# Graph attention on eight cores: the half sum moved ahead of the next first scores in each step

## The chip, the cores and the metric

The kernel runs on all 8 cores of one Trainium2 chip. Each core does one of the eight graphs, with the same program and no traffic between the cores. The time of a run is the device time of the slowest core in microseconds (us). TensorE is written PE in the rows, VectorE DVE, ScalarE ACT, GpSimd POOL and SyncE SP.

## The reference

One graph has 1500 nodes with 64 features. With `x` the nodes, `adj` a symmetric 0/1 matrix with a unit diagonal, 4 heads of width 16, and `h = relu(layernorm(x))`:

```python
f_self  = h @ attention_kernel[head]          # 1500 x 16
f_other = (h @ attention_kernel_2[head]).T    # 16 x 1500
scores  = f_self @ f_other                    # 1500 x 1500, per head
masked  = leaky_relu(adj * scores, 0.2) / 4 + where(adj == 0, -1e9, 0)
attn    = softmax(masked) * (adj != 0)
out     = x + relu(attn @ (h @ kernel[head]) + bias)   # heads side by side
```

## The kernel before

The score matrix is worked on in its transposed form. The 1500 columns are cut into 3 chunks of 500 (`CHUNKS`, `CN`), the 1500 rows into 12 tiles of 125 (`TILES`, `P`). A unit is one tile in one chunk, and there are 36 of them. A unit has four heads, taken in two pairs, so the main loop has 72 **steps** (`STEPS`), 24 to a chunk. Even steps do a unit's first pair, odd steps its second.

One step `i` passes through three engines:

- TensorE, `first_scores(i)`: two matmuls, one per head of the pair, write four times the scores (`self_4k`) into one of three PSUM slots (`score_ps`, `SLOTS = 3`). It waits until ScalarE has read the slot's previous content, the exponentials of step `i - 3` (`exp_made`).
- VectorE, `relu_mask(i)` (L615): one instruction over the slot, `max(.., 0) + mask`, in place. It waits for the first scores.
- TensorE, `second_scores(i)`: two matmuls add the plain scores (`self_k`) to the same slot, which makes of four times relu plus once the score the leaky relu up to a scale. It waits for `relu_mask(i)` (`relu_v`).
- ScalarE, `exps(i)` (L490): one exponential over the slot into `probs` in SBUF (a ring of 6 steps).
- TensorE, `sum_half(u, half)`: the weighted sum over the nodes of unit `u`, for one half (250) of the 500 columns and all four heads, added up in PSUM (`acc_ps`) over the 12 tiles of a chunk. It is done two steps behind: step `i` does half `i % 2` of unit `(i - 2) // 2`. Half 0, in even steps, waits for the unit's second exponential, that of step `i - 1`; half 1, in odd steps, waits for nothing new.

Each engine runs its own instructions in the order in which they are written; semaphores are the only tie between engines. The order on TensorE is set by the loop over `i` at L857. After the work of some steps it also does preparations (`PREP_AT`: projections and transposes for chunks 1 and 2 behind steps 0, 2, 4, 6 and 10, a check on the size of the scores behind 60 and 63), and behind steps 26 and 50 `turn_acc`, which transposes the finished chunk. At steps 26 and 50 the half sum opens a new chunk in `acc_ps`, and so it waits until ScalarE has copied the old one away (`read_acc`, L503, behind the exponential of step 25 or 49). SyncE's loads of the adjacency wait for the masks that GpSimd makes, and neither of them waits for TensorE's order.

Of the kernel before, what the change touches and what calls it, by code (L numbers as in the profile page):

```python
# [66 lines left out]
def gat_program(nc, x, adj_t, adj, w, bias, out):  # L67
# [8 lines left out]
    with ctx:  # L76
# [652 lines left out]
        def _(pe):  # L729
# [35 lines left out]
            def turn_acc(c):  # L765
                pe.wait_ge(acc_read, c + 1)
                prep_free(pe, ("turn", c))
                for j in range(JT):
                    late = c == CHUNKS - 1 and j >= JT // 2
                    if late:  # L770
                        pe.wait_ge(acc_read, CHUNKS + 1)
                    ins = nc.tensor.transpose((turned_late if late else turned)[:, j, :], acc_sb[:, tile(j)], ident[:, :])  # L772
                    if j == JT - 1 or c == CHUNKS - 1 and j == JT // 2 - 1:
                        ins.then_inc(prep_made, 1)

            def prepare(use):
                prep_free(pe, use)
                if use[0] == "hT":
                    make_hT(use[1])
                elif use[0] == "proj":  # L780
                    pe.wait_ge(hT_made, use[1] + 1)
                    make_proj(use[1], PLAIN, prep_ps).then_inc(prep_made, 1)
                elif use[0] == "feats":
                    make_feats(use[1], prep_ps).then_inc(prep_made, 1)
                elif use[0] == "norm":
                    make_norm()
                else:
                    turn_top()

            def scores(i, moving, first):  # L790
                c, m, pr = step(i)
                for hh in range(2):
                    ins = mm(score_ps[0:P, i % SLOTS, hh, 0:CN], other_k[rows(hh), m // JT, pr, tile(m % JT)],  # L793
                             moving[rows(hh), c, pr, :], start=first, stop=not first, skip_group_check=True)
                return ins

            def first_scores(i):
                c, m, pr = step(i)
                if i >= SLOTS:
                    pe.wait_ge(exp_made, i - SLOTS + 1)  # L800
                if i < PAIRS:
                    pe.wait_ge(stacked, 2 * i + 2)
                    pe.wait_ge(times_4, i + 1)
                elif i == SLOTS - 1:

                    pe.wait_ge(feats_made, 1)
                elif pr == 0 and c == 0 and m % JT == 0:
                    pe.wait_ge(spread_in[m // JT - 1][OTHER], 16 * 4)
                elif pr == 0 and c and m == 0:
                    pe.wait_ge(spread_in[c - 1][SELF], 16 * 4)  # L810
                    pe.wait_ge(times_4_late, c)
                scores(i, self_4k, True).then_inc(first_s, 1)

            def second_scores(i):
                pe.wait_ge(relu_v, i + 1)
                scores(i, self_k, False).then_inc(second_s, 1)

            def sum_half(u, half):

                c, m = divmod(u, TILES)  # L820
                if u == UNITS - 1:

                    pe.wait_ge(exp_made, STEPS + half)
                if half == 0:
                    pe.wait_ge(exp_made, PAIRS * (u + 1))
                    if m == 0 and c:
                        pe.wait_ge(acc_read, c)
                    if m % JT == 0 and c == 0:
                        pe.wait_ge(feats_made, m // JT + 1)
                part = slice(HALF * half, HALF * half + HALF)  # L830
                for h in range(H):
                    pr, hh = divmod(h, 2)
                    ins = mm(acc_ps[32 * h:32 * h + OC, part], feats[:, m, h, :],  # L833
                             probs[:, (PAIRS * u + pr) % RING, hh, part], start=m == 0 and half == 0,
                             stop=m == TILES - 1, skip_group_check=True)
                ins.then_inc(summed, 1)
# [20 lines left out]
            for i in range(STEPS + 2):  # L857
                if i < STEPS:
                    second_scores(i)
                if i + 2 < STEPS:  # L860
                    first_scores(i + 2)
                if i >= 2:
                    sum_half((i - 2) // 2, i % 2)
                if i in PREP_AT:
                    prepare(PREP_AT[i])
                if i % CHUNK_STEPS == TURN_LAG and CHUNK_STEPS <= i < STEPS:
                    turn_acc(i // CHUNK_STEPS - 1)
# [85 lines left out]
```

## Time and profile before

| | |
|---|---|
| median of 3 runs | 120.39 us (120.35, 120.39, 121.78) |
| profiled execution, its own time | 119.6 us |
| its span, first to last instruction of the slowest core | 117.6 us |
| spans of the eight cores | 117.4 to 117.6 us |
| mean granted TensorE clock, by core | 0.990 to 0.998 |
| busy, share of the span | PE 93%, DVE 85%, ACT 69%, POOL 43% |
| the chain that ended last | PE 82%, ACT 6%, DVE 4%, DMA 2% |

The profiled execution is one run, with the recorder on; 2.0 us of its time lie outside the span. A busy share is the time in which at least one instruction of the engine is open. TensorE's instructions overlap, so 93% does not say that it could not take in more. The chain is followed back from the last instruction to whatever released it.

### The profile page before, as it was taken

Reading aid. Unit: us, or ns where it says so; the run is one execution under the profiler, and the core shown is the slowest. Engines: PE = TensorE matmul, PEld = TensorE weight load, DVE = VectorE, ACT = ScalarE, POOL = GpSimd, SP = SyncE. Lnnn points to the kernel's source line nnn. Section 1 sums busy time; section 2 is a strip of 40 time slices with the busy share of each in tenths; the row PEclk is TensorE's granted clock in tenths of the full one; section 3 lists DMA queues with packets and bytes.
Section 4 is the critical chain, followed back from the end, with each engine's and each line's share of the span. In section 5 each row is a group of like instructions: output and inputs, shape, how many; then the busy total and the mean of one; then the engine's idle time right before and its main releaser. Section 6 shows DMA issues by size and latency. Waiting matters only on the chain.

```text
span 117.6 us, 2448 instructions; the slowest of 8 cores (117.4 to 117.6 us)
## 1 busy us (share of the span) xinstructions
PE 109.1 (93%) x954; PEld 40.7 (35%) x954; DVE 100.0 (85%) x116; ACT 81.1 (69%) x90; POOL 50.3 (43%) x79
## 2 busy tenths in 40 slices
PE   5999997999999999999999999999999999999920
PEld 2334532225353333334333333333333332333210
DVE  5869998967969999997999999999799997999150
ACT  4014457885868788886878888788688866788620
POOL 6662999347430999898999500000052000000000
PEclk9999999999999999999999999999999999999998
DMA  3899931338679958127000000000000000020002
GB/s 62 185 178 348 365 114 46 90 76 289 202 229 310 297 215 297 60 33 321 0 0 6 0 0 0 6 0 0 0 0 6 0 0 0 6 89 0 3 8 56
DMA packets 4098, 11.45 MB, mean 97 GB/s; under 512 B 690, under 2 KB 2866, under 8 KB 4082
## 3 DMA queue, kind: packets, MB, share of 16 engines
q1 hardware_dynamic: 4082, 11.24, 31.1%
q8 instruction: 9, 0.15, 0.5%
q14 instruction: 7, 0.06, 0.2%
HBM read 9.82 MB, written 0.39 MB: 87 GB/s over the span
## 4 chain that ended last, share of the span: by engine, by line
PE 82%; ACT 6%; DVE 4%; DMA 2%; issue 1%; POOL 1%; ACTq 0%
PE score_ps L793 36%; PE acc_ps L833 33%; PE score_ps L743 3%; ACT probs L490 3%; DMA x_sb<-x 2%; PE prep_ps L743 2%; PE prep_ps L747 2%; ACT acc_sb L503 2%; PE prep_ps L772 1%; PE prep_ps L739 1%; POOL rstd L367 1%; PE prep_ps L759 1%; ACT hT L464 1%; ACT high L467 1%; PE score_ps L854 1%
## 5 line engine op out<-in xcount | busy, mean ns | idle before, releaser
L615 DVE SCALAR_TENSOR_TENSOR score_ps<-score_ps,mask 125x1000 f32<-125x1000 f32 x72 | 84.4, 1206 | 5.0 <-PE score_ps L793 2.4
L490 ACT ACTIVATE probs<-score_ps 125x1000 f32<-125x1000 f32 (+1 forms) x73 | 72.1, 992 | 15.5 <-PE score_ps L793 12.3
L833 PE MATMUL acc_ps<-probs,feats 125*32 125x250 f32 x576 | 45.1, 386 | 0.7 <-ACT acc_sb L503 0.5
L793 PE MATMUL score_ps<-self_k,other_k 64*125 64x500 f16 x144 | 30.5, 421 | 0.0
L793 PE MATMUL score_ps<-self_4k,other_k 64*125 64x500 f16 x144 | 28.9, 398 | 1.0 <-ACT probs L490 0.8
L388 POOL TENSOR_SCALAR mask<-adj_f 125x500 bf16<-125x500 f32 x36 | 21.7, 625 | 9.1 <-DMA adj_f<-adj_t 8.5
L793 PEld LDWEIGHTS score_ps<-self_k,other_k 64*125 64x125 f16 x144 | 9.5, 129 | 27.3 <-issue 14.2
L833 PEld LDWEIGHTS acc_ps<-probs,feats 125*32 125x32 f32 x576 | 11.5, 108 | 18.1 <-issue 17.0
L793 PEld LDWEIGHTS score_ps<-self_4k,other_k 64*125 64x125 f16 x144 | 9.5, 129 | 12.9 <-ACT probs L490 10.1
L427 POOL TENSOR_TENSOR res<-res,bias_bc 125x256 f32<-125x256 f32 x2 | 1.5, 730 | 19.8 <-DVE res L634 19.8
L464 ACT ACTIVATE hT<-prep_ps 64x500 f32<-64x500 f32 x3 | 1.7, 581 | 8.6 <-PE prep_ps L739 8.6
L841 PE MATMUL score_ps<-warm 128*128 128x500 bf16 x14 | 6.0, 622 | 1.2 <-DVE warm L657 1.2
L378 POOL TENSOR_SCALAR self_4k<-self_k 128x1000 f16<-128x1000 f16 x2 | 5.4, 2722 | 3.7 <-DMA self_k<-low 3.6
L411 POOL TENSOR_TENSOR norm_sq<-clipped 128x500 bf16<-128x500 f16 x6 | 6.1, 1021 | 0.5
L367 POOL TENSOR_TENSOR rstd<-var_e,half_neg 125x4 f32<-125x4 f32 x3 | 3.4, 1140 | 3.1 <-DVE var_e L564 3.1
L629 DVE RECIPROCAL rec<-prep_ps 125x16 f32<-125x16 f32 (+1 forms) x3 | 0.7, 241 | 4.1 <-PE prep_ps L772 4.1
L408 POOL TENSOR_SCALAR clipped<-high 128x500 f16<-128x500 f16 x6 | 3.6, 604 | 0.5
L467 ACT ACTIVATE high<-score_ps 128x500 f16<-128x500 f32 x4 | 2.3, 587 | 2.0 <-PE score_ps L743 2.0
L743 PE MATMUL score_ps<-hT,w_scaled 128*128 128x500 f32 x8 | 3.6, 591 | 0.0
L841 PEld LDWEIGHTS score_ps<-warm 128*128 128x128 bf16 x14 | 1.9, 146 | 4.4 <-issue 3.2
L607 DVE TENSOR_TENSOR low<-prep_ps,high 128x500 f16<-128x500 f32 x2 | 1.4, 679 | 1.6 <-ACT high L467 1.6
L503 ACT ACTIVATE acc_sb<-acc_ps,tiny 128x500 f32<-128x500 f32 (+1 forms) x4 | 2.2, 569 | 0.8 <-PE acc_ps L833 0.8
(73 smaller groups left out, 50.7 us busy)
## 6 DMA issues: line engine op xcount, KB each, us to landing
adj_f<-adj_t SPq DMA_DIRECT2D x8, 1000.0 KB, 8.9
adj_f<-adj_t SPq DMA_DIRECT2D x4, 250.0 KB, 6.9
x_sb<-x SPq DMA_DIRECT2D x1, 256.0 KB, 5.0
out<-res SPq DMA_DIRECT2D x2, 128.0 KB, 1.8
other_k<-high SPq DMA_DIRECT2D x4, 62.5 KB, 3.8
other_k<-low SPq DMA_DIRECT2D x4, 62.5 KB, 3.8
self_k<-high SPq DMA_DIRECT2D x4, 62.5 KB, 2.9
self_k<-low SPq DMA_DIRECT2D x4, 62.5 KB, 2.4
```

What stands on the lines that cost most here:

```text
L367: nc.gpsimd.tensor_tensor(rstd[:, t], var_e[:, t], half_neg[:, t], ALU.pow).then_inc(ln_g, 1)
L378: nc.gpsimd.tensor_scalar(self_4k[:, k, :, :], self_k[:, k, :, :], 4.0, None, ALU.mult)\
L388: nc.gpsimd.tensor_scalar(mask[:, u, :], adj_f[0:P, g % ADJ_RING, CN * m:CN * m + CN], -1.0, MASK, ALU.add, ALU.mult).then_inc(mask_made, 1)
L408: nc.gpsimd.tensor_scalar(clipped[:, :], high[:, n, :], CLIP, -CLIP, ALU.min, ALU.max)\
L411: nc.gpsimd.tensor_tensor(norm_sq[:, n, :], clipped[:, :], clipped[:, :], ALU.mult)\
L490: nc.scalar.activation(probs[:, i % RING, :, part], score_ps[0:P, i % SLOTS, :, part], ACT.Exp, scale=EXP_SCALE).then_inc(exp_made, 1)
L503: nc.scalar.activation(acc_sb[:, part], acc_ps[:, part], ACT.Identity, bias=tiny[:, :])\
L615: nc.vector.scalar_tensor_tensor(bank, bank, 0.0, mask[:, i // PAIRS, :].unsqueeze(1).to_broadcast([P, 2, CN]), ALU.max, ALU.add).then_inc ...
L743: return mm(bank[:, 0:CN], w_scaled[:, first:first + 128], hT[:, cols(k)], start=True, stop=True)
L793: ins = mm(score_ps[0:P, i % SLOTS, hh, 0:CN], other_k[rows(hh), m // JT, pr, tile(m % JT)], moving[rows(hh), c, pr, :], start=first, stop ...
L833: ins = mm(acc_ps[32 * h:32 * h + OC, part], feats[:, m, h, :], probs[:, (PAIRS * u + pr) % RING, hh, part], start=m == 0 and half == 0, s ...
L841: mm(score_ps[:, SLOTS - 1, 1, 0:CN], warm[:, 0:128], warm[:, :], start=True, stop=True)
```

## The change

In each step of the loop the call of `sum_half` stands ahead of the call of `first_scores`, where it stood behind it. The same instructions are issued, with the same semaphores and counts.

```diff
             for i in range(STEPS + 2):
                 if i < STEPS:
                     second_scores(i)
+                if i >= 2:
+                    sum_half((i - 2) // 2, i % 2)
                 if i + 2 < STEPS:
                     first_scores(i + 2)
-                if i >= 2:
-                    sum_half((i - 2) // 2, i % 2)
                 if i in PREP_AT:
                     prepare(PREP_AT[i])
```

TensorE in an odd and the next even step, before. L793 with `self_k` is a second score, with `self_4k` a first score for two steps on, L833 the half sum; a row stands for one or several matmuls, and the brackets name the semaphores that it waits for.

```order
L793 MATMUL score_ps<-self_k,other_k 125x500 [waits relu_v]
L793 MATMUL score_ps<-self_k,other_k 125x500
L793 MATMUL score_ps<-self_4k,other_k 125x500 [waits exp_made]
L793 MATMUL score_ps<-self_4k,other_k 125x500
L833 MATMUL acc_ps<-probs,feats 32x250 x4
L793 MATMUL score_ps<-self_k,other_k 125x500 [waits relu_v]
L793 MATMUL score_ps<-self_k,other_k 125x500
L793 MATMUL score_ps<-self_4k,other_k 125x500 [waits exp_made]
L793 MATMUL score_ps<-self_4k,other_k 125x500
L833 MATMUL acc_ps<-probs,feats 32x250 [waits exp_made]
L833 MATMUL acc_ps<-probs,feats 32x250 x3
```

The same two steps with the change:

```order
L793 MATMUL score_ps<-self_k,other_k 125x500 [waits relu_v]
L793 MATMUL score_ps<-self_k,other_k 125x500
L833 MATMUL acc_ps<-probs,feats 32x250 x4
L793 MATMUL score_ps<-self_4k,other_k 125x500 [waits exp_made]
L793 MATMUL score_ps<-self_4k,other_k 125x500
L793 MATMUL score_ps<-self_k,other_k 125x500 [waits relu_v]
L793 MATMUL score_ps<-self_k,other_k 125x500
L833 MATMUL acc_ps<-probs,feats 32x250 [waits exp_made]
L833 MATMUL acc_ps<-probs,feats 32x250 x3
L793 MATMUL score_ps<-self_4k,other_k 125x500 [waits exp_made]
L793 MATMUL score_ps<-self_4k,other_k 125x500
```

Between a second score and the half sum there is no first score any more; in the even step both waits on `exp_made`, which want the same exponential, now have the half sum in front.

TensorE at step 26, where a chunk is turned (L772 is the transposes), before:

```order
L793 MATMUL score_ps<-self_k,other_k 125x500 [waits relu_v]
L793 MATMUL score_ps<-self_k,other_k 125x500
L793 MATMUL score_ps<-self_4k,other_k 125x500 [waits exp_made]
L793 MATMUL score_ps<-self_4k,other_k 125x500
L833 MATMUL acc_ps<-probs,feats 32x250 [waits acc_read,exp_made]
L833 MATMUL acc_ps<-probs,feats 32x250 x3
L772 MATMUL prep_ps<-ident,acc_sb 125x128 [waits feats_made,acc_read]
L772 MATMUL prep_ps<-ident,acc_sb 125x128 x3
```

And with the change:

```order
L793 MATMUL score_ps<-self_k,other_k 125x500 [waits relu_v]
L793 MATMUL score_ps<-self_k,other_k 125x500
L833 MATMUL acc_ps<-probs,feats 32x250 [waits acc_read,exp_made]
L833 MATMUL acc_ps<-probs,feats 32x250 x3
L793 MATMUL score_ps<-self_4k,other_k 125x500 [waits exp_made]
L793 MATMUL score_ps<-self_4k,other_k 125x500
L772 MATMUL prep_ps<-ident,acc_sb 125x128 [waits feats_made,acc_read]
L772 MATMUL prep_ps<-ident,acc_sb 125x128 x3
```

Here the first score for step 28 now stands behind the wait on `acc_read`.

## Rows read from the trace of the kernel before

**Rows 1.** Costliest groups: line, engine, operation, count | busy us, mean ns | idle before, releasers.
```profile
L615 DVE SCALAR_TENSOR_TENSOR score_ps<-score_ps,mask 125x1000 f32<-125x1000 f32 x72 | 84.4, 1206 | 5.0 <-PE score_ps L793 2.4
```

**Rows 2.** Chain of waits, steady stretch: start us, length us, what.
```profile
64.77 0.75 PE score_ps L793 x4
65.53 0.56 PE acc_ps L833 x8
```

**Rows 3.** Timeline, TensorE, two steps: start, length, engine, instruction [idle before, releaser].
```profile
63.58 0.42 PE L793 MATMUL score_ps<-self_k,other_k 64*125 64x500 f16 x2
63.84 0.38 PE L793 MATMUL score_ps<-self_4k,other_k 64*125 64x500 f16 x2
64.14 0.63 PE L833 MATMUL acc_ps<-probs,feats 125*32 125x250 f32 x8
64.70 0.42 PE L793 MATMUL score_ps<-self_k,other_k 64*125 64x500 f16 x2
65.10 0.13 PEld L793 LDWEIGHTS score_ps<-self_4k,other_k 64*125 64x125 f16 x2 [0.27 <-ACT probs L490]
65.10 0.42 PE L793 MATMUL score_ps<-self_4k,other_k 64*125 64x500 f16 x2
65.46 0.63 PE L833 MATMUL acc_ps<-probs,feats 125*32 125x250 f32 x8
66.02 0.43 PE L793 MATMUL score_ps<-self_k,other_k 64*125 64x500 f16 x2
```

**Rows 4.** Timeline, VectorE and ScalarE, the same two steps, one instruction each.
```profile
63.13 1.21 DVE L615 SCALAR_TENSOR_TENSOR score_ps<-score_ps,mask 125x1000 f32<-125x1000 f32 x1
64.26 1.21 DVE L615 SCALAR_TENSOR_TENSOR score_ps<-score_ps,mask 125x1000 f32<-125x1000 f32 x1
65.57 1.21 DVE L615 SCALAR_TENSOR_TENSOR score_ps<-score_ps,mask 125x1000 f32<-125x1000 f32 x1
64.05 1.00 ACT L490 ACTIVATE probs<-score_ps 125x1000 f32<-125x1000 f32 x1 [0.31 <-PE score_ps L793]
```

**Rows 5.** Timeline, TensorE, steps 70 and 71, where no first score is left.
```profile
108.47 0.42 PE L793 MATMUL score_ps<-self_k,other_k 64*125 64x500 f16 x2
108.82 0.63 PE L833 MATMUL acc_ps<-probs,feats 125*32 125x250 f32 x8
109.38 0.42 PE L793 MATMUL score_ps<-self_k,other_k 64*125 64x500 f16 x2
```

**Rows 6.** Chain of waits: VectorE and ScalarE each releasing TensorE.
```profile
6.95 0.44 DVE normed L570
7.52 0.59 PE prep_ps L739 x4
109.85 0.60 ACT probs L490
110.58 1.09 PE acc_ps L833 x16
```

**Rows 7.** Timeline, TensorE, the turn behind step 26.
```profile
51.98 0.43 PE L793 MATMUL score_ps<-self_4k,other_k 64*125 64x500 f16 x2
52.64 0.63 PE L833 MATMUL acc_ps<-probs,feats 125*32 125x250 f32 x8 [0.23 <-ACT acc_sb L503]
53.83 0.42 PE L793 MATMUL score_ps<-self_k,other_k 64*125 64x500 f16 x2
```

**Rows 8.** Chain of waits: the preparation behind step 4.
```profile
22.97 1.05 PE prep_ps L743 x2
```

**Rows 9.** Timeline, VectorE, the instructions of steps 0 and 1 merged.
```profile
13.97 2.31 DVE L615 SCALAR_TENSOR_TENSOR score_ps<-score_ps,mask 125x1000 f32<-125x1000 f32 x2
```

**Rows 10.** Busy time by stretch: PE, PEld, DVE, ACT, POOL, granted clock, DMA.
```profile
14.00:28.00 14.00, 12.84 (x97) 5.01 (x95) 11.74 (x14) 9.20 (x13) 10.00 (x17) 1.00 0.39 109
```

**Rows 11.** Costliest groups: warm-up matmuls of one shape, at the start and later.
```profile
L841 PE MATMUL score_ps<-warm 128*128 128x500 bf16 x14 | 6.0, 622 | 1.2 <-DVE warm L657 1.2
L845 PE MATMUL score_ps<-warm 128*128 128x500 bf16 x4 | 1.0, 373 | 0.0
```

## The prediction

> **What bounds the kernel now.** I read the chain of waits first. In the steady stretch it never leaves TensorE: scores and half sums alternate without a gap [rows 2]. That looks like a full engine, but the 0.75 us for four score matmuls hold a wait, so I went to the timeline of two steps [rows 3]. From the second score at 63.58 to the first score is 0.26 us, from there 0.30 to the half sum, 0.56 to the next second score: 1.12 us of undisturbed work a step. The other step takes 1.32 (64.70 to 66.02), because its first score comes only at 65.10, and the weight load in front of it names ScalarE as what it waited for. Two steps thus take 2.44 us, 1.22 a step.
>
> The timeline of the other engines closes the loop [rows 3, 4]. The second score of 63.58 lets the exponential start at 64.05 (0.47 later), which takes 1.00 and ends at 65.05; the first score that needs its slot starts at 65.10 (0.05), the half sum 0.36 later, and 0.56 after that the second score of two steps on: 0.47 + 1.00 + 0.05 + 0.36 + 0.56 = 2.44. This loop sets the pace: TensorE to ScalarE and back once in two steps.
>
> VectorE is not the limit, though it is busy nearly all the time with 72 instructions of 1206 ns [rows 1]. Each starts when its first score is done: first scores at 63.84 and 65.10 are followed by VectorE at 64.26 and 65.57, 0.42 and 0.47 later [rows 3, 4]. It has no scores waiting in front of it. The instruction of 64.26 is even recorded as starting before the one of 63.13 ends (64.34); where VectorE has work in hand, two instructions take 2.31 us, so the second starts some 1.11 after the first [rows 9]. That VectorE lives from hand to mouth is the fact that decides here.
>
> **The change, term by term.** Nothing is added or removed: the half sum's 8 passes and the first score's 2 matmuls change places in steps 2 to 69 (70 and 71 have no first score). No DMA and no other queue moves.
>
> *The old loop opens.* The half sum no longer stands between the wait for ScalarE and the next second score. What is late next is VectorE: a first score now goes out 0.56 us later after its second score, and VectorE, with nothing in hand, starts later by as much.
>
> *The new loop.* From a second score to the half sum behind it: 0.35, read where no first score lies between (108.47 to 108.82) [rows 5]. Half sum to the next matmul: 0.56 [rows 3, 5]. First score to VectorE's start: a first score that follows a half sum does not get the short overlapped form (0.38 long) but the 0.42 one, so 0.47 [rows 3, 4]. VectorE: 1.21 [rows 4]. Its end to the second score of the same step: not seen, as TensorE is never early enough. From below: the same kind of matmul waits 0.05 for ScalarE [rows 3, 4]; from above: 0.13, which lies between the end of a VectorE instruction and an fp32 matmul that it released [rows 6]. ScalarE releases an fp32 matmul just as fast, 0.13 [rows 6], so the two engines do not differ and the kind of matmul does; I take the 0.05 of the same kind. Sum: 0.35 + 0.56 + 0.47 + 1.21 + 0.05 = **2.64 us for two steps**, against 2.44: +0.10 a step.
>
> Three other loops could be longer and are not. TensorE alone: 0.35 + 0.56 + 0.26 = 1.17 a step, 2.34 for two. VectorE alone: 2.22 to 2.42. ScalarE with the even step's half sum in front, over three steps: 0.47 + 1.00 + 0.08 + 0.56 + 0.47 + 1.21 + 0.05 = 3.84 (0.08 lies between the 0.05 and 0.13 above), 1.28 a step, and only even steps have it.
>
> *Where it applies.* Behind steps 0 to 10 preparations of about 1.05 us [rows 8] give VectorE time to catch up; there only TensorE's own step counts, 1.12 to 1.17. I take 0.05 for 11 steps: 0.55 us. From step 13 to 71 the new loop holds: 58 x 0.10 = 5.8 us.
>
> *The two turns.* At step 26 TensorE stands until the chunk has been copied: it began the first score at 51.98 and the half sum at 52.64, and the next second score came at 53.83 [rows 7]. The first score lay inside that wait. Now it comes behind the half sum and adds its 0.35 to the stand, 0.15 more than the 0.20 already counted for two steps; VectorE's part of the turn then falls on a VectorE that is late already, about 0.1 (an estimate from the 0.15). So 0.25 each, 0.5 for two. At steps 60 and 63 the check's matmuls are cover again, about -0.15.
>
> *The end.* The last second score, its exponential and the sums behind it keep their order and their length.
>
> Sum: 0.55 + 5.8 + 0.5 - 0.15 = **+6.7 us**. The profiled execution took 119.6 us and would take 126.3. The median of the runs shown is 120.39, 0.8 above it, so the changed kernel's median would be **127.1 us**.
>
> Bounds. With the first score in its short form and no release delay (0.42 and 0.02, the second as good as none), two steps take 2.56: 58 x 0.06 = 3.5, in all +4.4, 124.8. With a release of 0.13 they take 2.72: 58 x 0.14 = 8.1, in all +9.0, 129.4.
>
> **The rivals.**
>
> *Slower still, the same loop with a release of 0.13*: 129.4, as above. Against it stands that the two engines' releases are equal [rows 6].
>
> *No difference.* The half sum would use the time in which TensorE waits for ScalarE in every second step (64.70 + 0.26 = 64.96 to 65.10), and VectorE's delay would be absorbed. For it: that wait is real. Against it: the wait is 0.14 us in two steps, and the delay 0.56 a step. 120.4.
>
> *Faster: the loop through ScalarE is what costs now, and it opens.* If VectorE kept up, TensorE's own 2.34 would set the pace: 58 x 0.05 = 2.9 us less, 117.5. The point that decides: from a first score to the second score of the same step TensorE has 0.26 + 0.35 + 0.56 + 0.26 = 1.43 us of other work, and VectorE's way takes 0.47 + 1.21 + 0.05 = 1.73. The rival needs that to be under 1.43; the rows say it is 0.30 over. VectorE's own spacing limits it too: 1.11 by [rows 9]. The Trainium skill (VectorE: DVE Perf Modes, The DRAIN you can't avoid) says that the next VectorE operation does not start until the pipeline of the one before has emptied; with whole instructions of 1.21 back to back this rival would give 2.42 for two steps, 119.8, and so no measurable gain. The trace shows closer starts than that sentence has it.
>
> *Much slower: TensorE's clock falls.* TensorE would stand still some 0.3 us in every second step. One shape takes 622 ns in the first microseconds and 373 later [rows 11], a factor of 1.67; on TensorE's 1.33 us of the loop that is 0.89 more for two steps, and if half of the 29 pairs had it, 13 us: about 140. Against it: between 14 and 28 us TensorE already stands 1.16 us of 14 idle at a granted clock of 1.00 [rows 10], its level of 2.4 GHz. The Trainium skill (TensorE: Matmul & The Clock Gate, A second HAM failure mode: psum-queue depth-cycling) tells of a kernel whose short idle times between groups of matmuls made the clock swing between its two levels. No row here shows that.
>
> **How the numbers follow.** The forecast at +0.06 to +0.12 a step gets 0.76, the slow release 0.08, no difference 0.07, faster 0.04, the fallen clock 0.05. About 2% is what a measurement of this kernel can tell from no change, 118.0 to 122.8 us. So slower has 0.76 + 0.08 + 0.05 = 0.89, within 0.07, faster 0.04. The range runs from just under the lower bound's 124.8, at 124.5, to just above the slow release, at 130.0, and leaves out the last three cases, 0.16.
>
> **What would show it.** In the steady stretch two steps should take 2.64 us, with one wait of TensorE for VectorE of about 0.3 us ahead of a second score in every pair, and no wait for ScalarE ahead of the first scores. The chain should alternate between TensorE and VectorE (1.2 us of each pair), where it now stays on TensorE. VectorE's idle time should grow from 5.0 us by about the 6.7. The stand at a turn, from first waiting matmul to the next second score, should be 0.35 longer. The prediction is wrong if VectorE starts late by less than the half sum's 0.56, if TensorE's waits are on ScalarE still, or if single matmuls become longer.

## The result, and the profile after

The changed kernel took 127.41 us (median of 4 runs, 127.22 to 128.63) against 120.94 for the kernel before in the same comparison: a ratio of 1.062, 95% interval 1.059 to 1.066. On another occasion it was 126.69 against 119.95, 1.057 (1.054 to 1.060). Slower, by 6.5 and 6.7 us of the medians; the forecast was +6.7 and 127.1 us. The ratio goes by the fast runs of either kernel alone, and so is not the quotient of the two medians (1.054).

| | before | after |
|---|---|---|
| profiled execution, span | 119.6, 117.6 us | 127.4, 125.4 us |
| spans of the eight cores | 117.4 to 117.6 | 124.2 to 125.4 |
| two steps, mean of steps 34 to 48 | 2.437 us | 2.643 us |
| second score of step 2 to that of step 71 | 91.66 us | 98.78 us |
| busy PE, DVE, ACT (share of the span) | 93%, 85%, 69% | 89%, 82%, 65% |
| granted TensorE clock, by core | 0.990 to 0.998 | 0.989 to 0.998 |

The lines on two steps and on steps 2 to 71 are worked out from the starts of the second scores in the timeline of the slowest core. The page of the changed kernel, the chain's shares and VectorE's group, which answers to [rows 1]:

```profile
PE 53%; DVE 29%; ACT 6%; issue 5%; DMA 2%; POOL 1%; ACTq 0%; DVEq 0%
L615 DVE SCALAR_TENSOR_TENSOR score_ps<-score_ps,mask 125x1000 f32<-125x1000 f32 x72 | 86.3, 1206 | 11.9 <-PE score_ps L793 11.5
```

VectorE's instruction kept its 1206 ns. The matmuls of the first scores went from 398 to 420 ns on the mean and those of the second scores from 421 to 415: before, the first scores had the short form, 0.38 for 0.42, in every second step [rows 3], and now they follow a half sum and do not, as forecast. VectorE's idle time grew from 5.0 to 11.9 us, 6.9 us more, close to the 7.1 that steps 2 to 71 lost, and the chain, which had 4% on VectorE, has 29%. In the steady stretch the chain (start, length, what) goes round the loop of the prediction, where before it stayed on TensorE [rows 2]:

```profile
67.25 1.22 DVE score_ps L615
68.47 0.04 issue
68.51 0.42 PE score_ps L793 x2
68.94 0.56 PE acc_ps L833 x8
69.50 0.37 PE score_ps L793 x2
69.87 0.02 issue
69.89 1.22 DVE score_ps L615
```

From VectorE's start at 67.25 to the next one of the chain at 69.89 are 2.64 us, two steps. The same stretch in the timeline (as [rows 3]; PEld are weight loads, with the idle time before them and what ended it):

```profile
65.35 0.42 PE L793 MATMUL score_ps<-self_4k,other_k 64*125 64x500 f16 x2
65.87 0.13 PEld L793 LDWEIGHTS score_ps<-self_k,other_k 64*125 64x125 f16 x2 [0.39 <-DVE score_ps L615]
65.87 0.42 PE L793 MATMUL score_ps<-self_k,other_k 64*125 64x500 f16 x2
66.22 0.63 PE L833 MATMUL acc_ps<-probs,feats 125*32 125x250 f32 x8
66.78 0.42 PE L793 MATMUL score_ps<-self_4k,other_k 64*125 64x500 f16 x2
67.08 0.13 PEld L793 LDWEIGHTS score_ps<-self_k,other_k 64*125 64x125 f16 x2 [0.16 <-DVE score_ps L615]
67.08 0.42 PE L793 MATMUL score_ps<-self_k,other_k 64*125 64x500 f16 x2
67.43 0.63 PE L833 MATMUL acc_ps<-probs,feats 125*32 125x250 f32 x8
67.99 0.43 PE L793 MATMUL score_ps<-self_4k,other_k 64*125 64x500 f16 x2
68.51 0.42 PE L793 MATMUL score_ps<-self_k,other_k 64*125 64x500 f16 x2
65.81 1.21 DVE L615 SCALAR_TENSOR_TENSOR score_ps<-score_ps,mask 125x1000 f32<-125x1000 f32 x1
```

From first score to second score TensorE needs 0.26 us where it does not wait. It took 0.52 (65.35 to 65.87) and 0.30 (66.78 to 67.08): it waits for VectorE in both steps, 0.26 and 0.04 us. The half sum follows its second score after 0.35, and VectorE's instruction that ends at 65.81 + 1.21 = 67.02 releases the second score of 67.08.

The weight loads of the scores (engine, tile and line, what they waited for: us in all, how often, longest) waited for ScalarE before; in the changed kernel that line is gone. The first row is of the kernel before. The second is of the changed kernel; before, that line had 12.6 us in 31 waits:

```profile
PEld score_ps L793 <- ACT probs L490: 10.1, 34, 1.2
PEld score_ps L793 <- DVE score_ps L615: 15.7, 48, 0.7
```

### The profile page after: what moved, and what is told of

It is laid out like the page before. It is cut to its first block, busy times and chain, and to the rows that moved or that the text cites. A ratio compares the mean times of both kernels' runs of the same rounds, so it can differ in the third digit from the quotient of the medians.

```text
span 125.4 us, 2448 instructions; the slowest of 8 cores (124.2 to 125.4 us)
## 1 busy us (share of the span) xinstructions
PE 111.5 (89%) x954; PEld 40.5 (32%) x954; DVE 102.5 (82%) x116; ACT 81.2 (65%) x90; POOL 49.6 (40%) x79
## 4 chain that ended last, share of the span: by engine, by line
PE 53%; DVE 29%; ACT 6%; issue 5%; DMA 2%; POOL 1%; ACTq 0%; DVEq 0%
DVE score_ps L615 25%; PE score_ps L793 23%; PE acc_ps L833 19%; PE score_ps L743 3%; ACT probs L490 3%; DMA x_sb<-x 2%; PE prep_ps L743 2%; PE prep_ps L747 2%; ACT acc_sb L503 1%; PE prep_ps L772 1%; PE prep_ps L739 1%; PE prep_ps L759 1%; POOL rstd L367 1%; ACT hT L464 1%; ACT high L467 1%
## 5 line engine op out<-in xcount | busy, mean ns | idle before, releaser
L615 DVE SCALAR_TENSOR_TENSOR score_ps<-score_ps,mask 125x1000 f32<-125x1000 f32 x72 | 86.3, 1206 | 11.9 <-PE score_ps L793 11.5
L833 PE MATMUL acc_ps<-probs,feats 125*32 125x250 f32 x576 | 45.1, 386 | 2.1 <-ACT probs L490 1.0
L793 PE MATMUL score_ps<-self_k,other_k 64*125 64x500 f16 x144 | 30.1, 415 | 3.5 <-DVE score_ps L615 0.2
L793 PE MATMUL score_ps<-self_4k,other_k 64*125 64x500 f16 x144 | 30.5, 420 | 0.0
L388 POOL TENSOR_SCALAR mask<-adj_f 125x500 bf16<-125x500 f32 x36 | 21.1, 610 | 8.0 <-DMA adj_f<-adj_t 7.3
L793 PEld LDWEIGHTS score_ps<-self_4k,other_k 64*125 64x125 f16 x144 | 9.5, 129 | 27.8 <-issue 27.7
L833 PEld LDWEIGHTS acc_ps<-probs,feats 125*32 125x32 f32 x576 | 11.5, 108 | 20.1 <-issue 12.4
L793 PEld LDWEIGHTS score_ps<-self_k,other_k 64*125 64x125 f16 x144 | 9.5, 129 | 18.8 <-DVE score_ps L615 15.7
L841 PE MATMUL score_ps<-warm 128*128 128x500 bf16 x14 | 5.2, 550 | 1.2 <-DVE warm L657 1.2
L739 PE MATMUL prep_ps<-ident,normed 125*64 125x125 f32 x12 | 1.8, 274 | 1.8 <-DVE normed L570 1.8
```

Of the source, the lines that this page charges most:

```text
L388: nc.gpsimd.tensor_scalar(mask[:, u, :], adj_f[0:P, g % ADJ_RING, CN * m:CN * m + CN], -1.0, MASK, ALU.add, ALU.mult).then_inc(mask_made, 1)
L615: nc.vector.scalar_tensor_tensor(bank, bank, 0.0, mask[:, i // PAIRS, :].unsqueeze(1).to_broadcast([P, 2, CN]), ALU.max, ALU.add).then_inc ...
L841: mm(score_ps[:, SLOTS - 1, 1, 0:CN], warm[:, 0:128], warm[:, :], start=True, stop=True)
```

## The experiments

Theory A is the prediction's: the loop second score, half sum, first score, VectorE, second score of two steps on. Rival B: what costs is the half sum's wait for ScalarE, now in front of the first score. Rival C: TensorE's own stream is broken up, and every moved half sum costs its share.

### The half sum ahead in the odd steps only

```diff
                 if i < STEPS:
                     second_scores(i)
+                if i >= 2 and i % 2 == 1:
+                    sum_half((i - 2) // 2, i % 2)
                 if i + 2 < STEPS:
                     first_scores(i + 2)
-                if i >= 2:
+                if i >= 2 and not (i % 2 == 1):
                     sum_half((i - 2) // 2, i % 2)
```

> The half sum goes ahead of the first score in odd steps only, where it waits for nothing new; even steps stay as before. Theory A (the feed of VectorE: a loop from a second score over half sum, first score and VectorE's instruction back to the second score of two steps on, which ties steps of one parity only): one parity is enough to set the pace, so two steps take 2.64 us again and nearly the whole loss is there, +6.0 us against the kernel before (ratio 1.05), and not half of it. Rival B (the half sum's wait for ScalarE, which now stands in front of the first score): odd half sums have no such wait, so no loss, 0 us. Rival C (TensorE's own stream is broken up, and each moved half sum costs its share): half of the loss, +3.2 us.

Measured: 125.58 us against 119.63, +5.95, ratio 1.051 (1.046 to 1.056). Two steps take 2.644 us. The chain of this kernel:

```profile
62.06 1.22 DVE score_ps L615
63.28 0.04 issue
63.32 0.43 PE score_ps L793 x2
63.75 0.56 PE acc_ps L833 x8
64.31 0.37 PE score_ps L793 x2
64.68 0.02 issue
64.70 1.22 DVE score_ps L615
```

The odd half sum waits for nothing, and moving it alone costs nearly the whole loss. B and C both miss.

### The half sum ahead in the even steps only

The edit is the same with `i % 2 == 0`.

> The half sum goes ahead in even steps only, where it waits for ScalarE. Theory A: 2.64 us for two steps, +6.1 us against the kernel before. Rival B: the whole loss, +6.5 us, and 0 in the odd kernel. Rival C: half, +3.2 us. With the odd kernel: A says that the two losses add up to about twice the loss of the whole change, B and C that they add up to once.

Measured: 125.79 us against 119.63, +6.2, ratio 1.052 (1.047 to 1.058), two steps 2.643. B would fit this kernel by itself, but not the one before. The two halves of the change cost 6.0 and 6.2, together 12.1, where the whole change costs 6.5 to 6.7. From the second score of step 2 to that of step 71 the traces have 6.05 and 5.96 for the halves and 7.12 for the whole. The costs do not add up because the loop ties steps of one parity: one loop of 2.64 us for two steps holds up all other steps, and the second such loop, beside it, takes the same time. The 1.1 us that the odd half lacks lie in even steps that it leaves alone: the two turns (0.36 each) and step 60 (0.39).

### VectorE's instruction shortened, in either order

Mask and relu are done on 250 of a head's 500 columns only; the rest of the computation goes on with what is in the slot.

```diff
-                bank = score_ps[0:P, i % SLOTS, :, 0:CN]
+                bank = score_ps[0:P, i % SLOTS, :, 0:250]
...
-                    bank, bank, 0.0, mask[:, i // PAIRS, :].unsqueeze(1).to_broadcast([P, 2, CN]),
+                    bank, bank, 0.0, mask[:, i // PAIRS, 0:250].unsqueeze(1).to_broadcast([P, 2, 250]),
```

In the order of the kernel before:

> The kernel before, but VectorE's instruction in each step covers only 250 of the 500 columns of a head, and the mask and relu of the other 250 are left out: some 0.69 us instead of 1.21 (an estimate: 0.96 ns a column of the 1000, and a fixed 0.17). Theory A: before, the pace is set by the loop through ScalarE, in which VectorE has no part, so 2.44 us for two steps stay and the time stays within 1% of the kernel before (0 us). Were VectorE's busy time the bound of the kernel before, 72 x 0.52 us would bring it down by many us, to TensorE's own 1.13 a step, -5 us or more.

In the changed order:

> The changed kernel with the same shortened VectorE instruction (250 of 500 columns of a head). Theory A: the loop through VectorE shrinks from 2.64 to 2.12 us and falls under TensorE's own 2.33 to 2.34 for two steps; since the loop through ScalarE is open here, the change now makes the kernel faster: -1.9 us against the kernel before and against the short instruction in the old order. Rivals B and C: the loss does not hang on VectorE's length, so the loss stays, +6.5 us against the short instruction in the old order.

Measured: 119.55 us in the old order, ratio 0.9996 (0.998 to 1.001) to the kernel before, and 117.31 in the changed order, ratio 0.979 (0.975 to 0.983). VectorE's instruction took 686 ns. The first row is of the old order, the group of VectorE in the page; the others are the chain with the changed order.

```profile
L615 DVE SCALAR_TENSOR_TENSOR score_ps<-score_ps,mask 125x500 f32<-125x500 f32 x72 | 49.4, 686 | 36.3 <-PE score_ps L793 35.1
```

```profile
62.72 0.57 PE score_ps L793 x4
63.28 0.56 PE acc_ps L833 x8
63.84 0.57 PE score_ps L793 x4
64.41 0.60 PE acc_ps L833 x8
```

In the old order 72 x 0.52 = 37 us of VectorE's work are gone, and the time does not move: two steps take 2.437 us as before. So VectorE, 85% busy, was no part of what set the pace. (The two lengths give 1.04 ns an element, (1206 - 686) / 500, and a fixed 0.17 us; the 0.96 ns of the expectation would give 0.65 us and not its 0.69.) In the changed order the same cut turns a loss of 6.5 us into a gain of 2.3: VectorE's loop falls out, the loop through ScalarE is open, and TensorE runs without waiting, 2.29 us for two steps. That is the prediction's faster rival, with its condition met: VectorE's way is then 0.47 + 0.69 + 0.05 = 1.21 us, under the 1.43 of TensorE's other work. The gain was 0.4 us larger than expected by the medians, and 1.0 by the traces: from step 2 to 71 this kernel takes 88.78 us, 2.9 less than the kernel before. The medians show less of it, as in each of its four runs one core's span is 0.45 to 1.0 us above the median core's. TensorE alone takes 2.29 and not 2.34. Its second scores, which need not wait, have the short form (0.37 for 0.42), and in every second step the half sum follows after 0.31 and not 0.35:

```profile
62.91 0.37 PE L793 MATMUL score_ps<-self_k,other_k 64*125 64x500 f16 x2
63.22 0.63 PE L833 MATMUL acc_ps<-probs,feats 125*32 125x250 f32 x8
64.04 0.37 PE L793 MATMUL score_ps<-self_k,other_k 64*125 64x500 f16 x2
64.38 0.63 PE L833 MATMUL acc_ps<-probs,feats 125*32 125x250 f32 x8
```

The sum had not allowed for that; why the other half sums come 0.03 us later was not tested.

### VectorE's instruction over 400 columns, changed order

The edit is that of the 250 columns with 400, so mask and relu of the last 100 are left out.

> The changed kernel with VectorE's instruction over 400 of the 500 columns of a head (mask and relu of the other 100 left out). From 686 ns for 500 elements and 1206 for 1000 it should take 1.00 us for 800. Theory A: 0.35 + 0.56 + 0.47 + 1.00 + 0.05 = 2.43 to 2.44 us for two steps, just the 2.44 of the old order; with the turns and the early steps +1.0 to +1.3 us against the kernel before (ratio 1.01). A theory in which the loss does not hang on VectorE's length expects the +6.5 us of the whole change; one in which it sets in by a threshold between 250 and 500 columns and is then constant expects either that or the -2 us of the 250 columns.

Measured: 121.12 us against 119.95, +1.2, ratio 1.014 (1.008 to 1.021). The group of VectorE:

```profile
L615 DVE SCALAR_TENSOR_TENSOR score_ps<-score_ps,mask 125x800 f32<-125x800 f32 x72 | 71.9, 999 | 19.5 <-PE score_ps L793 18.8
```

Two steps take 2.434 us, 0.209 less than with 1206 ns: every nanosecond of VectorE's instruction counts in full (0.207 cut, 0.209 gained), as it must on the only loop that is closed. That 2.434 is so close to the 2.437 of the old order is chance: with 686 ns the changed order runs at 2.29, so no other loop of 2.44 is left in it. There is no threshold down to here; with 686 ns VectorE has left the loop, and TensorE's 2.29 is the floor.

### The old order at the two turns

```diff
+                if i >= 2 and i not in (CHUNK_STEPS + 2, 2 * CHUNK_STEPS + 2):
+                    sum_half((i - 2) // 2, i % 2)
                 if i + 2 < STEPS:
                     first_scores(i + 2)
-                if i >= 2:
+                if i >= 2 and not (i not in (CHUNK_STEPS + 2, 2 * CHUNK_STEPS + 2)):
                     sum_half((i - 2) // 2, i % 2)
```

> The change in all steps but 26 and 50, where a chunk is turned and the half sum waits for ScalarE's copy: there the first score stays in front. Theory A with the prediction's term for the turns: the 0.25 us of each turn go away and with them the 0.10 of that step, so 0.3 to 0.4 us each, 0.6 to 0.7 us less than the whole change; from the second score of step 26 to that of step 27 it should take 2.2 to 2.3 us, as in the kernel before, and not 2.56. If the turns cost nothing of their own, the time is that of the whole change within 0.2 us.

The whole change beside it, on the same chip:

> The changed kernel as it is, on the same chip as the two others, for the small differences between them: by theory A 0.6 to 0.7 us above the kernel with the old turns, 5 to 6 us above the one with 400 columns, and 6.5 us above the kernel before.

Measured: 126.52 us (ratio 1.055, 1.052 to 1.058) against 126.69 with the whole change (1.057, 1.054 to 1.060). By the medians the two cannot be told apart. The traces can: from the second score of step 2 to that of step 71 this kernel takes 98.09 us on its slowest core, the whole change 98.81. That is 0.72 for two turns, 0.36 each, as expected; the medians show 0.17 of it, as in four of this kernel's six runs one core's span is 0.7 us or more above the median core's, and in one of the whole change's six. The median core itself took 123.80 against 124.55 us, 0.75 less. TensorE at step 26, the whole change first, then this kernel:

```profile
53.95 0.42 PE L793 MATMUL score_ps<-self_k,other_k 64*125 64x500 f16 x2
54.96 0.63 PE L833 MATMUL acc_ps<-probs,feats 125*32 125x250 f32 x8 [0.59 <-ACT acc_sb L503]
55.52 0.43 PE L793 MATMUL score_ps<-self_4k,other_k 64*125 64x500 f16 x2
56.50 0.42 PE L793 MATMUL score_ps<-self_k,other_k 64*125 64x500 f16 x2
```

```profile
53.15 0.42 PE L793 MATMUL score_ps<-self_k,other_k 64*125 64x500 f16 x2
53.49 0.42 PE L793 MATMUL score_ps<-self_4k,other_k 64*125 64x500 f16 x2
54.15 0.63 PE L833 MATMUL acc_ps<-probs,feats 125*32 125x250 f32 x8 [0.23 <-ACT acc_sb L503]
55.35 0.42 PE L793 MATMUL score_ps<-self_k,other_k 64*125 64x500 f16 x2
```

TensorE stands 0.59 us for ScalarE's copy with the first score behind that wait, and 0.23 where the first score comes first: the first score's 0.35 lies inside the wait or behind it. From the second score of step 26 to that of step 27 are 2.55 us (53.95 to 56.50) and 2.20 (53.15 to 55.35), as expected.

### The late start of one core

In the profiled execution of the changed kernel the slowest core's span is 125.4 us, of the others 124.2 to 124.7. From step 2 to 71 all eight take 98.78 to 98.81; the second score of step 2 starts at 18.39 us on the slowest and at 17.41 to 17.68 on the others. The rows are VectorE's and GpSimd's on the slowest core, then VectorE's on core 1 of the same execution:

```profile
3.88 0.81 DVE L552 TENSOR_SCALAR mean<-sums 125x4 f32<-125x4 f32 x1
3.93 0.74 POOL L415 MEMSET feats<- 125x768 f32 x1
```

```profile
3.82 0.17 DVE L552 TENSOR_SCALAR mean<-sums 125x4 f32<-125x4 f32 x1
4.02 0.42 DVE L554 TENSOR_TENSOR centred<-x_sb,mean 125x256 f32<-125x256 f32 x1
```

VectorE's mean took 0.17 us on cores 1 and 3. On the slowest it ended at 4.69, with GpSimd's memset at 4.67, though by the record it began 0.05 before that memset. On the five others it took 0.22 to 0.55 and ended at 3.89 to 3.90, with the memset ahead (hT, 2.52 + 1.35 = 3.87). The profiled executions of the kernels other than the two below agree: on five of their 72 cores the mean started at 3.88 us or later; it took 0.68 to 0.81, and the second score of step 2 started at 18.39 to 18.40. On the 67 others it started at 3.85 or earlier, and that second score at 17.76 at the latest. Two kernels asked whether the memset holds it. In the first, more memsets follow it (the buffer and its semaphore are declared further up):

```diff
             nc.gpsimd.memset(feats[:, :, :, D:], 0.0).then_inc(zero_made, 1)
+            for k in range(2):
+                nc.gpsimd.memset(scratch[:, k, :], 0.0).then_inc(scratch_made, 1)
             rstd_of(0)
```

> The kernel before with two more memsets of 125x768 on GpSimd, into a buffer that nothing reads, behind the one at L415, so that GpSimd writes from 3.9 to about 6.1 us. It asks about the start of the slowest core of the changed kernel's profile, where VectorE's mean of 125x4 took 0.81 us and ended with GpSimd's memset, and the main loop began 0.7 us later. Theory P (such a short tensor_scalar on VectorE, once it meets a running GpSimd memset at its start, is held until the memset ends): var_e at L564, which starts at 5.3 to 5.4 and is of the same kind, now lasts 0.5 to 0.8 us instead of 0.17 on every core, and its end falls together with the end of a memset, while the operations with two inputs (L554, L557) keep their 0.42. Rival Q (the 0.81 us came from the late landing of the load alone): every VectorE operation keeps its length, and only GpSimd's power (L367) starts later, at 6.1.

Measured: 120.15 us in one run, against a median of 119.64. VectorE and GpSimd on the slowest core (L568 is the former L564):

```profile
4.86 0.42 DVE L563 TENSOR_REDUCE var_s<-squared 125x4 f32<-125x256 f32 x1
5.31 0.74 DVE L568 TENSOR_SCALAR var_e<-var_s 125x4 f32<-125x4 f32 x1
4.61 1.42 POOL L419 MEMSET scratch<- 125x768 f32 x2
```

On all eight cores var_e lasted 0.69 to 0.74 us instead of 0.17 and ended with the last memset (5.31 + 0.74 = 6.05; 4.61 + 1.42 = 6.03), while the operations with two inputs, under the memsets too, kept 0.42, and so did the reduction ahead of it (var_s, 4.86). The second score of step 2 started at 18.07 to 18.09. In the second kernel the memset stands behind `rstd_of(0)`:

> The kernel before with the memset at L415 put behind GpSimd's power (L367), out of the way of VectorE's first statistics. Theory P: no core has the 0.81 us any more, however late its first load lands (after 3.4 us it had it before); as few cores have it in the kernel before, the median stays within 0.5% (0 to -0.4 us). Rival Q: a core with a load after 3.4 us still starts its main loop 0.7 us late. The main loop itself keeps 2.44 us for two steps.

Measured: 119.68 us against 119.64, ratio 0.9994 (0.998 to 1.001): no difference that can be measured. No core's first load came late enough in this execution to show the 0.81 us in either order, so what the move is worth in such a case stays open. The spans point the way of theory P: in 5 of the 17 runs beside it one core was 0.7 us or more above the median core, in its own 12 none (0.6 at most); that is too few to show it.

## Why the prediction was right, and which of its terms were not

- **The pace of the old order.** The loop through ScalarE, 2.44 us for two steps, with VectorE off it: the shortened instruction in the old order left 2.437 and the time unmoved. That VectorE is off it is shown. That it is ScalarE's loop rests on the sum of its rows, on the weight loads that waited for ScalarE, and on the 2.29 of the short instruction once the half sum has left this loop; ScalarE's own instruction was not changed in any run.
- **The new loop.** 2.64 forecast, 2.643 measured. Its least certain term, VectorE's release of a second score, was taken as 0.05 between bounds of 0.02 and 0.13; by the rows it is 0.06 (67.02 to 67.08). The slow release, 129.4 us, is out.
- **The waits.** One wait of about 0.3 us in two steps was forecast. From step 13 to 29 the trace has it so: the second score of step 13 comes 0.56 us after the first score ahead of it (36.35 to 36.91), a wait of 0.30, and that of step 14 after 0.26 (37.82 to 38.08), without one. From step 30 on, behind the first turn, there are mostly two, 0.26 and 0.04: both parities run round the loop, staggered, and TensorE meets both. The sum stays the same. No first score waits for ScalarE any more, as forecast.
- **Where it applies, and the turns.** From step 2 to 13 the change cost 0.42 us, where the sum had 0.55. The 58 steps behind it cost 0.103 each, 6.0 us for 5.8. A turn was to cost 0.25 more than its two steps. From step 25 to 27 and from 49 to 51 the change cost 0.36 and 0.35, 0.15 above the 0.21 of two steps elsewhere: the first score's 0.15 is there, the 0.1 put down to a VectorE that is late already is not. With the old order at the turns these two steps take 3.37 us, as in the kernel before.
- **The cover at the check, and the end.** These two terms were wrong. The sum took 0.15 off for the matmuls behind steps 60 and 63. From step 59 to 61 the change cost 0.39, 0.18 more than two steps do elsewhere, and from 61 to 65 it cost 0.41, four steps at the full 0.10: nothing was covered. And "the end keeps its length" held only behind the last second score: before, it came 0.91 us after the one ahead of it (108.47 to 109.38, [rows 5]), held up by TensorE's own work alone, and now 1.23 (115.94 to 117.17), since it too waits for VectorE. From step 69 to 71 the change cost 0.46, 0.25 more than two steps do elsewhere. In all, 0.42 + 6.0 + 0.3 + 0.18 + 0.25: steps 2 to 71 lost 7.1 us where 6.7 were summed.
- **The rivals.** No difference and faster are out. Faster came true where its own condition was met, with VectorE at 686 ns. The clock did not fall (0.989 to 0.998, against 0.990 to 0.998), though from step 30 on TensorE now waits in most steps: the swing that the Trainium skill tells of (TensorE: Matmul & The Clock Gate, A second HAM failure mode: psum-queue depth-cycling) is not seen in these runs.
- **The time.** 127.1 forecast, 127.41 measured; that it is so close is in part luck. The change costs 7.1 us, by steps 2 to 71 and by the median core (117.4 to 124.6 us), 0.4 more than the sum. The medians show 6.5 and 6.7 of it. A run's time is that of its slowest core, and in some runs of either kernel one core's span stands out: by 0.65 us or more above the median core in all four runs of the changed kernel in the first comparison; in the second in one of its six, against six of ten of the kernel before (0.55 or more). In the profiled execution that is the late start, 0.7 us, which is not of the change's making; whether it is so in the other runs their spans do not say.

## What to carry to other kernels

An engine that is 93% or 85% busy need not be what sets the pace: here it was a loop of two engines waiting for each other, and 37 us less work on the 85% engine changed nothing. When work is moved within an in-order stream, look for the loops that pass between the two places: the moved piece leaves one loop and joins another, and the new pace is the longest loop that is left, in which each term then counts in full. Half of such a change can cost nearly as much as the whole, so test the halves before adding up shares.

## What the runs showed of the hardware

A short VectorE operation (`tensor_scalar` on 125x4) that began under a GpSimd memset lasted until the memset ended, 0.68 to 0.81 us instead of 0.17; one that began 0.05 ahead of the memset did too, one that began 0.07 ahead (3.85 and 3.92, core 3 of the kernel before) kept 0.17. Operations with two inputs ran beside a memset in their usual 0.42, and a reduction too. The Trainium skill (Advanced Engine Details and Errata, GPSIMD Details) says that GpSimd shares a read and a write interface with VectorE, and that this conflicts with VectorE instructions in a two-port mode or with two SBUF inputs. That the two engines get in each other's way is what the rows show; beside a memset, two inputs were not enough for it (centred, from 4.02, under the memset from 3.92 on core 1: 0.42).

Releases between scores and the other engines are short and alike: 0.04 us from a matmul's recorded end to VectorE's start (65.77 to 65.81), 0.06 from VectorE's end to a matmul of this kind, and 0.05 from ScalarE's [rows 3, 4]; for an fp32 matmul it was 0.13 from either [rows 6].
